# First projection stage: x in three transfers, the weights in five, the second half of the tokens turned after the fourth product

### What is the reference?

```python
x = x + _layernorm(_L0_attn_ref(_layernorm(x), w_qkv, b_qkv, w_out, b_out))   # causal attention, 16 heads of 16
x = x + _layernorm(_L0_ffn_ref(_layernorm(x), ...))                           # 16 experts, 4 per token
x = x + _layernorm(_L1_attn_ref(_layernorm(x), ...))                          # causal attention with ALiBi
x = x + _layernorm(_L1_ffn_ref(_layernorm(x), ...))                           # binarised linear layer

def _L0_attn_ref(x, w_qkv, b_qkv, w_out, b_out):          # x here: 1024 x 256 for one sequence
    qkv = jnp.einsum('bsd,ed->bse', x, w_qkv) + b_qkv     # the stage that is changed: layernorm of x, then this
    ...
```

### What was edited?

The x transfers are tiles 0-1, 2-3 and 4-7. Ahead of the third one now stand the weights of the first two products; behind it come those of products 3 and 4 and of the values, each with its own semaphore. The first four tiles are rooted, transposed and copied in pairs. VectorE makes the first low part, then the second half's moments, then the second low part and the first copy-out, and only then normalises the second half. TensorE transposes the second half after product 4 (it was product 2), and the bias rows and late loads, which wait for that, follow it. Products wait for their own weights.

```diff
--- before.py
+++ after.py
@@ -67,7 +67,7 @@
 VALUES_MOST, START_WEIGHT = 3, 4.5
 
 HALF = 4
-
+X_PIECES = (slice(0, 2), slice(2, 4), slice(4, 8))
 
 Part = namedtuple("Part", "u first end")
 
@@ -543,10 +543,11 @@
     left = (first_left, second_left)
 
     if layer == 0:
-        x_arrived = [sem(n + f"x_arrived{u}") for u in range(2)]
-        (early_loaded, weights_loaded, biases_loaded, routing_loaded, masks_loaded, late_loaded, pos_loaded, ones_set, constants_set,
+        x_arrived = [sem(n + f"x_arrived{u}") for u in range(len(X_PIECES))]
+        weights_loaded = [sem(n + f"weights_loaded{piece}") for piece in range(HALF + 1)]
+        (early_loaded, biases_loaded, routing_loaded, masks_loaded, late_loaded, pos_loaded, ones_set, constants_set,
          select_made, pool_chain, sizes) = (sem(n + name) for name in (
-             "early_loaded", "weights_loaded", "biases_loaded", "routing_loaded", "masks_loaded", "late_loaded", "pos_loaded",
+             "early_loaded", "biases_loaded", "routing_loaded", "masks_loaded", "late_loaded", "pos_loaded",
              "ones_set", "constants_set", "select_made", "pool_chain", "sizes"))
 
         room = norm[:, 1].rearrange("p s d -> p (s d)")
@@ -560,13 +561,13 @@
         binary = t["x_own"][:, 0:DC, :]
         t["prepared"] = (3 + sum(2 * part + 1 for part in range(PARTS)) + 1 + MT_TILES * TOPK + TOPK - 1
                          + 2 * PARTS - 1 + 1 + 4 * DC)
-        t.update(masks_loaded=masks_loaded, late_loaded=late_loaded, weights_loaded=weights_loaded, pool_chain=pool_chain,
+        t.update(masks_loaded=masks_loaded, late_loaded=late_loaded, pool_chain=pool_chain,
                  pos_loaded=pos_loaded, sizes=sizes, select_made=select_made, early_loaded=early_loaded, binary=binary)
     else:
         x_own_arrived = sem(n + "x_own_arrived")
         t["x_own_arrived"] = x_own_arrived
     early = [(t["ident"], io["ident"]), (t["b_qk"], io["b_qk"])]
-    weights = [(t["w_qkv"][:, 0], io["w_qkv"][:, 0])]
+    pieces = [slice(m * P, (m + 1) * P) for m in (0, 2, 1, 3)] + [slice(2 * D, 3 * D)]
     masks = [(t["b_v"][:], io["b_v"]), (t["ident_b"][:], io["ident_b"])]
     for half in range(2):
         here = slice(ROWS * half, ROWS * half + ROWS)
@@ -600,17 +601,18 @@
 
     def sync(sp):
         if layer == 0:
-            for u in range(2):
-                sp.dma_start(x[:, 4 * u:4 * u + 4, :], io["x"][4 * u:4 * u + 4].rearrange("t p d -> p t d"))\
-                    .then_inc(x_arrived[u], 16)
-                if u == 0:
+            for u, tiles in enumerate(X_PIECES):
+                sp.dma_start(x[:, tiles, :], io["x"][tiles].rearrange("t p d -> p t d")).then_inc(x_arrived[u], 16)
+                if u == 1:
                     for dst, src in early:
                         sp.dma_start(dst[:], src).then_inc(early_loaded, 16)
-                    for dst, src in weights:
-                        sp.dma_start(dst, src).then_inc(weights_loaded, 16)
+                if u >= 1:
+                    for n, piece in enumerate(pieces):
+                        if (n < 2) == (u == 1):
+                            sp.dma_start(t["w_qkv"][:, 0, :, piece], io["w_qkv"][:, 0, :, piece]).then_inc(weights_loaded[n], 16)
             for dst, src in masks:
                 sp.dma_start(dst, src).then_inc(masks_loaded, 16)
-            sp.wait_ge(transposed, 2)
+            sp.wait_ge(transposed, 3)
             sp.dma_start(b_rows, io["b_rows"]).then_inc(biases_loaded, 16)
             for dst, src in ((idx, "topk_idx"), (chosen, "topk_weight"), (expert_no, "expert_no")):
                 sp.dma_start(dst, io[src]).then_inc(routing_loaded, 16)
@@ -652,10 +654,17 @@
             nc.vector.memset(t["idle_zeros"][:], 0.0).then_inc(t["idle_zeros_set"], 1)
             for u in range(2):
                 dve.wait_ge(x_arrived[u], 16)
-                ln.moments(dve, [(s, x[:, s, :]) for s in range(4 * u, 4 * u + 4)])
-                normalise(dve, u + 1, range(4 * u, 4 * u + 4))
-
-        for i in range(2 * HALF * layer, len(order)):
+                ln.moments(dve, [(s, x[:, s, :]) for s in range(2 * u, 2 * u + 2)])
+            for u in range(2):
+                normalise(dve, u + 1, range(2 * u, 2 * u + 2))
+            lower(dve, 0)
+            dve.wait_ge(x_arrived[2], 16)
+            ln.moments(dve, [(s, x[:, s, :]) for s in range(4, TB)])
+            lower(dve, 1)
+            leave_second(dve, 0)
+            normalise(dve, 3, range(4, TB))
+
+        for i in range(2 * HALF if layer else 2, len(order)):
             lower(dve, i)
             if i % HALF:
                 leave_second(dve, i - 1)
@@ -745,7 +754,8 @@
             nc.gpsimd.memset(t["select"][:], 0.0).then_inc(constants_set, 1)
             nc.gpsimd.memset(val[:], 1.0).then_inc(ones_set, 1)
             pool.wait_ge(constants_set, 2)
-            ln.root(pool, 0, 4, 4)
+            ln.root(pool, 0, 2, 2)
+            ln.root(pool, 2, 2, 4)
             make_select(pool)
             ln.root(pool, 4, 4, 8)
             for step in (prepare_biases, prepare_shares, prepare_binary):
@@ -826,6 +836,25 @@
             link(nc.gpsimd.tensor_tensor(binary[:, c, :], binary[:, c, :], w[:, c, :], ALU.add))
         assert t["prepared"] == chained[0]
 
+    def turned_pair(pair):
+
+        return psum[:, pair, :].rearrange("p (c t) -> p c t", c=DC)
+
+    def copy_pair(act, pair):
+
+        act.wait_ge(transposed, pair + 1)
+        nc.scalar.copy(normT[:, 0].rearrange("p (c t) -> p c t", t=C)[:, :, pair * C // 2:(pair + 1) * C // 2], turned_pair(pair))\
+            .then_inc(normT_done, 1)
+
+    def transpose_pair(pe, pair):
+
+        for s in range(2 * pair, 2 * pair + 2):
+            pe.wait_ge(norm_done, s + 1)
+            for d in range(DC):
+                last = nc.tensor.transpose(turned_pair(pair)[:, d, s % 2 * P:(s % 2 + 1) * P], norm[:, 0, s, d * P:(d + 1) * P],
+                                           t["ident"][:])
+        last.then_inc(transposed, 1)
+
     def turned(c):
         wide = (token_parts[c].end - token_parts[c].first) * P
         return psum[:, turned_at[c]:turned_at[c] + DC * wide // C, :].rearrange("p h c -> p (h c)").rearrange("p (c t) -> p c t", t=wide)
@@ -833,7 +862,7 @@
     def copy(act, c):
 
         u, first, end = token_parts[c]
-        act.wait_ge(transposed, c + 1)
+        act.wait_ge(transposed, c + 1 + (layer == 0))
         nc.scalar.copy(normT[:, u].rearrange("p (c t) -> p c t", t=C)[:, :, first * P:end * P], turned(c)).then_inc(normT_done, 1)
 
     def round_high(act, i):
@@ -849,12 +878,16 @@
                              bias=t["b_qk"][:, layer, m:m + 1]).then_inc(rounded, 1)
 
     def scalar(act):
-        copy(act, layer)
+        if layer:
+            copy(act, 1)
+        else:
+            for pair in range(2):
+                copy_pair(act, pair)
         for i in range(HALF * layer, len(order)):
             if layer and i == 2 * HALF:
                 copy(act, 2)
             round_high(act, i)
-            if layer == 0 and i == 1:
+            if layer == 0 and i == HALF - 1:
                 copy(act, 1)
             if i % HALF:
                 leave_first(act, i - 1)
@@ -892,7 +925,9 @@
     def product(pe, i):
         (u, first, end), m = order[i]
         earlier = [j for j in range(i) if product_bank(j) == product_bank(i)]
-        pe.wait_ge(normT_done, i // HALF + 1)
+        pe.wait_ge(normT_done, i // HALF + 1 + (layer == 0))
+        if layer == 0 and i < HALF:
+            pe.wait_ge(weights_loaded[i], 16)
         if earlier:
             pe.wait_ge(low_done, earlier[-1] + 1)
         for c in range(DC):
@@ -934,7 +969,8 @@
 
     def make_values(pe, v):
         if layer == 0 and v == 0:
-            pe.wait_ge(normT_done, 2)
+            pe.wait_ge(normT_done, 3)
+            pe.wait_ge(weights_loaded[HALF], 16)
         if layer and v == 0:
             for each in left:
                 pe.wait_ge(each, HALF)
@@ -953,13 +989,13 @@
             pe.wait_ge(t["idle_zeros_set"], 1)
             keep_busy(nc, t, 7, 27)
             pe.wait_ge(early_loaded, 16 * len(early))
-            transpose(pe, 0)
-            pe.wait_ge(weights_loaded, 16 * len(weights))
+            for pair in range(2):
+                transpose_pair(pe, pair)
         for i in range(HALF * layer, len(order)):
             if layer and i == 2 * HALF:
                 transpose(pe, 2)
             product(pe, i)
-            if layer == 0 and i == 1:
+            if layer == 0 and i == HALF - 1:
                 transpose(pe, 1)
             if i % HALF:
                 for a in range(PAIRS):
```

### What did one profiled run look like?

The page is one execution under the profiler, slowest core; times in us unless marked ns, Lnnn a source line. Parts: engine busy times, 40 slices in busy tenths (PEclk is TensorE's granted clock), DMA queues, the critical chain, the costliest instruction groups (busy, mean ns, idle before and its releaser), DMA issues.

```text
span 397.5 us, 6954 instructions; the slowest of 8 cores (393.7 to 397.5 us)
## 1 busy us (share of the span) xinstructions
PE 360.0 (91%) x2821; PEld 202.4 (51%) x2821; DVE 248.4 (62%) x440; ACT 165.5 (42%) x227; POOL 77.7 (20%) x150
## 2 busy tenths in 40 slices
PE   8599879999899899998999899999998799999984
PEld 3255544544334343445777676667663344544642
DVE  3455697889888986045235643344549888884374
ACT  1254402566565657963101022212340256679122
POOL 7368060042100104422310200000000000000074
PEclk9999995999999999999999999999999999999999
DMA  6360000000000702003262940000020000000001
GB/s 162 93 208 1 1 3 1 5 24 20 18 7 3 201 3 72 10 6 98 61 218 38 290 148 0 0 2 0 2 54 0 2 2 2 3 3 3 2 0 53
DMA packets 14909, 18.09 MB, mean 46 GB/s; under 512 B 4269, under 2 KB 10221, under 8 KB 14878
## 3 DMA queue, kind: packets, MB, share of 16 engines
q1 hardware_dynamic: 13214, 15.48, 13.5%
q0 software_dynamic: 1664, 2.17, 2.0%
HBM read 15.22 MB, written 0.66 MB: 40 GB/s over the span
## 4 chain that ended last, share of the span: by engine, by line
PE 62%; DVE 12%; ACT 8%; DMA 6%; SPq 5%; issue 4%; POOL 3%; POOLq 0%; ACTq 0%; DVEq 0%
PE psum L1109 12%; PE psum L1047 7%; DVE tops L1153 7%; PE psum L1096 7%; ACT prob L1130 7%; PE psum L1517 6%; PE psum L1073 6%; PE psum L902 5%; PE psum L919 5%; PE psum L946 4%; PE psum L1535 3%; DMA x<-in_x 3%; POOL rstd L501 2%; SPq L634 2%; PE psum L1315 2%
## 5 line engine op out<-in xcount | busy, mean ns | idle before, releaser
L1130 ACT ACTIVATE prob<-psum 128x1024 f32<-128x1024 f32 (+3 forms) x128 | 110.2, 893 | 89.2 <-PE psum L1096 88.1
L1153 DVE TENSOR_REDUCE tops<-psum 128x2 f32<-128x1024 f32 (+3 forms) x120 | 133.2, 1149 | 20.5 <-PE psum L1073 19.9
L1109 PE MATMUL psum<-prob,val 128*32 128x512 f32 (+7 forms) x640 | 61.6, 465 | 0.9 <-ACT prob L1130 0.9
L1073 PE MATMUL psum<-kT,qT 64*128 64x512 f32 (+3 forms) x288 | 57.2, 422 | 1.9 <-ACT prob L1130 1.6
L1096 PE MATMUL psum<-qT,kT 64*128 64x512 f32 (+7 forms) x320 | 56.4, 392 | 2.5 <-DVE tops L1153 1.5
L500 POOL TENSOR_SCALAR shifted<-moments 128x1 f32<-128x1 f32 (+2 forms) x23 | 5.0, 219 | 187.8 <-DVE moments L487 187.2
L1417 ACT ACTIVATE prob<-psum 128x256 f32<-128x256 f32 x22 | 8.4, 384 | 63.3 <-PE psum L1517 63.3
L1096 PEld LDWEIGHTS psum<-qT,kT 64*128 64x128 f32 x320 | 28.0, 189 | 12.3 <-DVE tops L1153 7.1
L1073 PEld LDWEIGHTS psum<-kT,qT 64*128 64x128 f32 x288 | 27.1, 194 | 13.5 <-ACT prob L1130 6.4
L1187 POOL DMA_DIRECT2D norm<-heads x32 | 15.9, 502 | 91.5 <-ACT heads L1139 91.4
L1047 PE MATMUL psum<-later_keys,eyes 64*128 64x256 bf16 (+2 forms) x288 | 27.5, 271 | 5.7 <-ACT prob L1130 2.6
(11 more groups left out here) (118 smaller groups left out, 411.5 us busy)
## 6 DMA issues: line engine op xcount, KB each, us to landing
prob<-in_w_in SPq DMA_DIRECT2D x14, 256.0 KB, 5.0
prob<-in_w_down SPq DMA_DIRECT2D x14, 128.0 KB, 5.7
w_qkv<-in_w_qkv SPq DMA_DIRECT2D x2, 768.0 KB, 8.6
w_qkv<-in_w_in SPq DMA_DIRECT2D x6, 256.0 KB, 4.8
x<-in_x SPq DMA_DIRECT2D x2, 512.0 KB, 7.3
norm<-heads POOLq DMA_DIRECT2D x32, 32.0 KB, 1.8
scratch<-in_w_down SPq DMA_DIRECT2D x8, 128.0 KB, 5.1
normT<-inverses POOLq DMA_DIRECT2D x4, 256.0 KB, 4.0
```

Source lines behind the costliest of these rows:

```text
L1073: last = nc.tensor.matmul(psum[:, slot_bank(s) + half, (a - a0) * keys:(a - a0 + 1) * keys], qT[halves[half], g, qc, a, j * P:(j + 1) * P] ...
L1109: last = nc.tensor.matmul(accs[h * VW:(h + 1) * VW, k % 2, q0 - qc * C:C], val[:, g, kb, h * VW:(h + 1) * VW], prob[:, v % PROBS, h // 2, ...
L1130: nc.scalar.activation(prob[:, v % PROBS, a0:a0 + per, :, 0:q1 - q0].rearrange("p a h q -> p h a q"), psum[:, slot_bank(s):slot_bank(s) + ...
L1153: nc.vector.reduce_max(tops[:, k, 0 if masked else 1, :, a0:a0 + per, j], psum[:, slot_bank(s):slot_bank(s) + 2, 0:per * keys] .rearrange( ...
```

### How fast was the old version?

| | |
|---|---|
| median of 3 runs | 399.96 us (398.41 to 402.38) |
| profiled execution, slowest core (core 5) | span 397.5 us; cores 393.7 to 397.5 us |
| TensorE matmul busy | 360.0 us (91%) |
| VectorE busy | 248.4 us (62%) |
| ScalarE busy | 165.5 us (42%) |
| GpSimd busy | 77.7 us (20%) |
| the chain that ended last | PE 62%, DVE 12%, ACT 8%, DMA 6%, SPq 5% |

### Faster or slower?

Run time went down by 1.1%.

| | before | after |
|---|---|---|
| median | 399.96 us (3 runs, ahead of the prediction) | 397.01 us (4 runs, 393.21 to 397.56) |
| after / before, ratio of the runs | | 0.9888, 95% interval 0.9841 to 0.9935 |
| profiled execution, slowest core (core 5 in both) | 397.5 us | 395.2 us |
| spans of the cores | 393.7 to 397.5 us | 389.0 to 395.2 us |

A further run of the kernel before was disturbed (435.96 us) and is left out of the ratio, as are, further down, the runs over 1.5% above the fastest of their kernel (four of 31 before, and one of ten with VectorE's old order). By the ratio the change takes 1.12% of 399.96 us, 4.5 us, with an interval of 2.6 to 6.4 us; the two medians differ by less, 2.95 us.

What follows compares the result with a forecast made beforehand. TensorE was taken to set the first stage's pace, held up by the transfer of x's second half. The terms 3.1 + 0.8 + 0.9 + 0.5 - 0.7 = 4.6 us gave 395.5 us, between 393.3 and 398.5.

Steps and rivals of the forecast that it cites:

- Main cause: First stage, between product 2 and the second half's transposes: TensorE's pause waiting for the second half of x goes, 3.1 us.
- Slow clock: First stage, behind the pause: full clock returns, saving 0.78 us in eight transposes and 0.87 in the first eight selections.
- Start: Before product 1: copying by pairs and not waiting for all 768 KB brings it from 10.89 to about 10.4, 0.5 us.
- New waits: First stage: waits for VectorE between low parts and for the second half's copy give back about 0.7 us, an estimate.
- counter-case: Before products 2 and 3: late short-row weights and masks pause TensorE, clock drops; about 402 us, chance 0.04 (slower by over 1%).

### Why was the prediction right, and where its terms were off?

The forecast was 395.5 us from 399.96, a gain of 4.6 us; the runs give a ratio of 0.9888 (0.9841 to 0.9935), 4.5 us with an interval of 2.6 to 6.4, and a median of 397.01 us. That 4.6 and 4.5 lie so close is partly luck: the sum was read from core 5, the one that lost most before the change, while in the mean of the eight cores attention started 3.55 us sooner.

**Main cause, a wait of TensorE for the second half of x: right on the profiled core and on three others.** Before the change the second half of x, issued behind 768 KB of weights, landed at 13.64 us on the profiled core, and TensorE stood still for 3.10 us between product 2 and the second half's transposes. After it TensorE is busy without a break from product 1 to the last selections, at full clock, and the stretch, the time from product 1 to the first attention matmul, is 33.7 us on all eight cores, where it was 34.0 to 38.6. With the old transfers and the new order of work the stretch was also 33.7 us on every core, though the second half landed at about 13.3 us on core 5; with the new transfers and the old order it was 33.6 to 34.9. So on cores 0, 3, 5 and 6, which waited 1.89 to 3.10 us, it was the wait for the second half that cost the time, with the slow clock behind it on cores 3 and 5, and either half of the change takes nearly all of it away.

**What the prediction left out: cores without that wait.** It took core 5 for all. On cores 1, 2 and 7 TensorE did not wait for the second half at all before the change: products 1 and 2 took 5.37 us (5.36 on core 7) instead of 3.70, at a granted clock of 0.50 for most of them, and the transposes followed at once. Their 1.5 us over the 33.7 were this slow clock. No traced execution of a changed order or changed transfers shows it, but neither does that of the kernel before with idle matmuls in its pause, whose start is the old one; what brought it on is open.

**That both halves are needed: not argued, and not so.** The change has two halves, new transfers and a new order of VectorE and TensorE, and the forecast told them as one mechanism. Measured at the start of attention in the mean of the cores, the new order alone brings 2.99 us, the new transfers alone 2.44, both together 3.55. What the transfers add to the new order is mostly the start: with the single weight transfer product 1 began at 11.45 us in the mean, with five at 10.87. Within the new order the place of the first low part is what counts: with VectorE's old order put back (the second half normalised ahead of the first low part), the rest of the change kept, the first selections waited 1.89 us for it on core 0, and the mean span of the cores was 393.4 us, no better than the 393.0 with the new transfers alone (395.5 before).

**Slow clock, 0.8 us in the second half's transposes and 0.9 in the selections behind them: the sum right, its cause half right.** On core 5 the 0.87 us of the selections was the clock: granted 0.50 before, 1.00 after. Of the 0.78 us in the transposes only about 0.35 was: with 12 idle matmuls put into the pause of the kernel before, at a clock of 1.00, they still took 1.47 us on core 4 instead of 1.04, because they ran at VectorE's pace, tile by tile. Both parts vanished together, since after the change all four tiles are ready when TensorE comes to them. The Trainium skill, in "TensorE: Matmul & The Clock Gate", Part 1, says that a gate passes the full or the half clock by how busy the engine has been recently. The trace agrees: 1.00 ahead of the pause of 3.10 us, 0.50 in the selections behind it, and no drop when the pause was filled.

**Start, product 1 put 0.5 us sooner: the step that failed on the profiled core.** The copy by pairs and the weights in pieces shortened the way from the end of the idle matmuls to product 1 from 2.06 us (10.89 - 8.83) to 1.59 (11.00 - 9.41), as forecast, though no row stood behind the 0.5. But the 27 idle matmuls ahead of it took 8.16 us in this execution and 7.58 before, so product 1 began 0.11 us later, not 0.5 sooner. The mean of the cores began 1.07 us sooner (11.94 to 10.87), because the same way shrank by 0.5 us on four cores and by 1.0 to 1.7 on cores 1, 2, 4 and 7, where the first half of x had been late.

**New waits, 0.7 us taken off for VectorE and for the copy of the second half: the other step that failed.** It was an estimate with no row behind it, and the chain shows no such wait. On the profiled core the stretch shrank by 4.88 us (38.59 to 33.71), which is 3.10 of pause, 0.78 and 0.87 of slow work, and 0.13 of small differences. The work of VectorE fits between the low parts, and the copy of the second half runs under the selections of product 3. So the sum on this core was 4.77 us instead of 4.6, with two errors, 0.6 and 0.7 us, that nearly cancel: luck.

**The prediction's counter-case, weights arriving late in short pieces, did not come.** Product 1 waits for the copy of the normalised tiles, not for weights (idle 0.73 us, ended by ScalarE), and products 2 to 4 wait for nothing.

**The profiled spans differ by only 2.3 us** (397.5 and 395.2), less than the 4.77 us won on that core before attention. The rest of the program, with no change of its instructions, took 348.0 us on it before and 350.5 after, and 345.2 on core 3 after; such differences between cores of one execution are there in both kernels, so the ratio over several runs is the measure, not one span. What set these differences was not tried. In the mean of the eight cores the rest took 347.0 us in both, and the mean span fell from 395.2 to 391.6 us, as much as attention came sooner: the gain of the first stage did reach the end.

### What carries over to other kernels?

When the chain runs through a transfer and the work behind it, there are two cures, to bring the transfer forward or to give the waiting engine other work; try each alone, since they may buy the same time. Moving the consumer later helps if the work put in its place doesn't itself stand behind the late data on another engine: here the first low part had to move ahead of the second half's moments. Arrivals differ between cores, so read the arrival and the clock on every core: here the core that set the time had lost 4.9 us and three others 1.5, for another reason. Value most a schedule whose length no longer depends on the arrival.

### What did the runs show of the hardware that was not expected?

The same transfers land at quite different times on the cores of one execution: the second half of x let its moments begin at 11.06 us on core 4 and at 13.67 on cores 0 and 5 in the kernel before.

The same 27 idle matmuls took 7.29 us on core 3 and 8.33 on core 0 of one execution after the change (timelines of the two cores, start us, us):

```profile
1.25 7.29 PE L463 MATMUL psum<-idle_zeros 128*128 128x512 bf16 x27 [1.25 <-DVE idle_zeros L654]
...
10.13 3.70 PE L937 MATMUL psum<-normT,w_qkv 128*128 128x512 f32 x8 [0.73 <-ACT normT L846]
```

```profile
1.25 8.33 PE L463 MATMUL psum<-idle_zeros 128*128 128x512 bf16 x27 [1.25 <-DVE idle_zeros L654]
...
11.18 3.70 PE L937 MATMUL psum<-normT,w_qkv 128*128 128x512 f32 x8 [0.73 <-ACT normT L846]
```

The weight loads of these matmuls tell where the time went: they come 0.43 us apart until 5.92 us on core 0 and only until 3.78 on core 3, and at half that distance from then on. It differs between executions too: on core 5 they were 0.43 us apart until 4.56 us before the change and until 5.49 after. The granted clock reads 1.00 in these rows throughout, so it doesn't show the cause.

After the change this is what is left of the differences between cores at the start of attention: product 1 follows the end of the idle matmuls by 1.6 us on each, and attention follows product 1 by 33.7.

The length of a pause alone did not tell whether the clock fell behind it. In the changed kernel with VectorE's old order put back, 2.69 us without a matmul on core 1 left it at 1.00, and 2.97 us on core 3 took it down to 0.55, as two pairs of stretches show (core 1, then core 3); in the kernel before, 2.47 us on core 3 brought it to 0.50.

```profile
14.60:17.29 2.69, 0.00 (x1) 0.00 (x1) 2.54 (x6) 0.69 (x1) 1.39 (x4) 1.00 0.05 15
17.29:20.50 3.21, 3.21 (x14) 1.52 (x16) 1.83 (x2) 1.08 (x2) 0.00 (x0) 1.00 0.00 0
```

```profile
14.02:16.99 2.97, 0.00 (x1) 0.00 (x0) 2.54 (x6) 0.69 (x1) 1.67 (x4) 1.00 0.15 34
...
18.11:21.67 3.56, 3.56 (x6) 1.18 (x5) 1.22 (x1) 0.67 (x1) 0.00 (x0) 0.55 0.00 0
```
